# Two layers' one-hot products cut into 64-column halves of the TensorE array

**Trace summary.** One profiled execution on the slowest core, in us unless ns is written; L12 is line 12 of the kernel. 1 busy time (PEld: TensorE's weight loads), 2 busy tenths in 40 slices (PEclk: granted clock), 3 DMA queues, 4 the chain that ended last, 5 costly groups with the idle time before them and its releaser, 6 DMA issues. The chain is left out here.

```text
span 7625.5 us, 142560 instructions
## 1 busy us (share of the span) xinstructions
PE 6712.5 (88%) x40064; PEld 5245.1 (69%) x40296; DVE 4552.1 (60%) x17372; ACT 2224.3 (29%) x4883; POOL 5904.4 (77%) x4715
## 2 busy tenths in 40 slices
PE   5888998998898998998898898989799997899995
PEld 4777877777787877877787787876455555455554
DVE  5777777777777777633333333326666664666666
ACT  2222222222222222222222222225333334333334
POOL 5888888888888888888888888874688885678876
PEclk7777777777777777767766767768899997999996
DMA  5333333333333333322222222223333334333234
GB/s 133 34 34 35 34 34 35 33 35 35 34 35 34 34 35 35 33 28 28 27 27 27 28 27 27 27 24 121 82 76 73 75 74 64 79 76 75 74 75 70
DMA packets 718022, 374.05 MB, mean 49 GB/s; under 512 B 550672, under 2 KB 668197, under 8 KB 717459
## 3 DMA queue, kind: packets, MB, share of 16 engines
q0 software_dynamic: 319648, 158.18, 20.8%
q1 hardware_dynamic: 395649, 210.89, 10.8%
q10 hardware_dynamic: 2482, 2.00, 0.1%
HBM read 289.60 MB, written 81.09 MB: 49 GB/s over the span
## 5 line engine op out<-in xcount | busy, mean ns | idle before, releaser
L666 POOL DMA_INDIRECT future<-sbuf,sidx x1564 | 2487.5, 1590 | 485.3 <-issue 457.9
L652 POOL DMA_INDIRECT gbuf<-in_x_dram,gidx x1564 | 1590.7, 1017 | 484.0 <-issue 469.2
L1574 PE MATMUL bank<-at_dst,rows 128*128 128x512 bf16 x3136 | 1201.6, 383 | 13.8 <-ACT rows L1539 1.3
L1572 PE MATMUL bank<-at_dst,rows 128*128 128x512 bf16 x2904 | 1115.5, 384 | 0.0
L1539 ACT CAST rows<-bank 128x384 bf16<-128x384 f32 x1568 | 749.6, 478 | 1227.6 <-PE bank L1558 1226.8
L1423 POOL DMA_INDIRECT gb<-x,nidx x640 | 789.5, 1234 | 246.8 <-issue 142.9
L1423 POOL DMA_INDIRECT gb<-h,nidx x640 | 788.9, 1233 | 239.9 <-issue 144.8
L1461 DVE TENSOR_SCALAR at_dst<-iota,metaf 128x512 bf16<-128x512 f16 x3136 | 941.2, 352 | 3.3 <-PE bank L1574 1.6
L978 PEld LDWEIGHTS bank<-w1pe,featT 96*128 96x128 f32 x3128 | 722.6, 269 | 305.8 <-issue 305.3
L979 PE MATMUL bank<-w1px,srcT 65*128 65x128 f32 x3128 | 815.7, 354 | 0.0
L978 PE MATMUL bank<-w1pe,featT 96*128 96x128 f32 x3128 | 815.7, 354 | 0.0
(11 more groups left out here) (260 smaller groups left out, 11113.6 us busy)
## 6 DMA issues: line engine op xcount, KB each, us to landing
laneb<-lanes SPq DMA_DIRECT2D x448, 224.0 KB
gbuf<-in_x_dram,gidx POOLq DMA_INDIRECT x1564
comb<-in_edge_attr_dram SPq DMA_DIRECT2D x391, 64.0 KB
future<-sbuf,sidx POOLq DMA_INDIRECT x1564, 3.2
blkb<-blkrow SPq DMA_DIRECT2D x240, 98.0 KB
future<-zero POOLq DMA_DIRECT2D x16, 800.0 KB, 17.9
fut<-future SPq DMA_DIRECT2D x100, 125.0 KB
gb<-x,nidx POOLq DMA_INDIRECT x644, 2.9
```

What stands on the lines that cost most here:

```text
L652: pool.indirect_dma_start(out=gbuf[:, b, q, :], out_offset=None, in_=x[:, :], in_offset=bass.IndirectOffsetOnAxis(ap=gidx[:, b, q:q + 1], ...
L666: pool.indirect_dma_start(out=future[q][:, :], out_offset=bass.IndirectOffsetOnAxis(ap=sidx[:, b, q:q + 1], axis=0), in_=sbuf[:, b, q, :], ...
L1572: pe.matmul(psHM[i % 2][:, :], rows16[:, j % AR, t % 2, 0:2 * D], at_dst[:, t % DR, :], start=(b == 0), stop=(b == BLOCKS - 1))
L1574: pe.matmul(psL[i % 2][:, :], rows16[:, j % AR, t % 2, 2 * D:4 * D], at_dst[:, t % DR, :], start=(b == 0), stop=(b == BLOCKS - 1)).then_in ...
```

**Starting point.**

| What | Value |
|---|---|
| median of three runs | 7638.08 us (7635.99 to 7638.25) |
| the profiled execution: its own time is its span | 7625.5 us |
| gathers of layer 1, first to last start | 5374.3 to 6365.7 us |
| gathers of layer 2, first to last start | 6506.9 to 7494.0 us |
| in the stretch 5600 to 6000 us: TensorE, VectorE, ScalarE, GpSimd busy | 376.29, 265.27, 156.62, 321.06 us |
| in that stretch: GpSimd's instructions, granted TensorE clock | 260, 0.99 |
| `apply` products (L1572, L1574) in both layers | 3136 blocks, two products each, 128x512 |
| gathers (L1423), each layer | 640, 1234 ns on average |

**Reference program.**

```python
def _sage_layer(x, src, dst, deg_inv, Wl, bl, Wr):
    n = x.shape[0]
    agg = jax.ops.segment_sum(x[src], dst, num_segments=n) * deg_inv
    h = agg @ Wl.T + bl + x @ Wr.T
    norm = jnp.maximum(jnp.linalg.norm(h, axis=-1, keepdims=True), EPS)
    return jax.nn.relu(h / norm)
h = _sage_layer(x, src, dst, deg_inv, Wl0, bl0, Wr0)
h = _sage_layer(h, src, dst, deg_inv, Wl1, bl1, Wr1)
```

**Change tried.** The products of `apply` had 128 columns of weights (the high and middle pieces side by side) and then again 128 (the low piece and 64 columns of zeros), each over the 512 destinations, so that a block took two products into two PSUM banks. Now each of the three pieces is a product of 64 columns. The pieces of the even block go to PSUM rows 0 to 63, those of the odd block to rows 64 to 127 of the same bank, in turn, so that two blocks take six products. The zero padding is gone, a super-block's end has two additions of 512 columns in place of three, and the products signal once for two blocks in place of once for each.

```diff
-        ADDS = POOLG + 3
+        ADDS = POOLG + 2
-            rows16 = tmp(f"rows16{layer}", [P, AR, 2, 4 * D], BF16)
+            rows16 = tmp(f"rows16{layer}", [P, AR, 2, PW], BF16)
...
-            psHM = bank[2:4]
-            psL = bank[4:6]
+            psHalves = bank[2:4]
...
                     def destinations(t):
                         if t >= DR:
-                            dve.wait_ge(t_ap, t - DR + 1)
+                            dve.wait_ge(t_ap, (t - DR) // 2 + 1)
...
                     def add_dense(i):
-                        dve.wait_ge(t_ap, BLOCKS * i + BLOCKS)
-                        add_window(at, psL[i % 2][0:D, :], SPAN, i, POOLG)
-                        add_window(at, psHM[i % 2][0:D, :], SPAN, i, POOLG + 1)
+                        dve.wait_ge(t_ap, BLOCKS // 2 * (i + 1))
+                        add_window(at, psHalves[i % 2][0:D, :], SPAN, i, POOLG)
                         dve.wait_ge(t_ms, i + 2)
-                        add_window(at, midsum[:, :], SPAN, i, POOLG + 2)
+                        add_window(at, upper[:, :], SPAN, i, POOLG + 1)
...
-                        pe.matmul(psHM[i % 2][:, :], rows16[:, j % AR, t % 2, 0:2 * D], at_dst[:, t % DR, :],
-                                  start=(b == 0), stop=(b == BLOCKS - 1))
-                        pe.matmul(psL[i % 2][:, :], rows16[:, j % AR, t % 2, 2 * D:4 * D], at_dst[:, t % DR, :],
-                                  start=(b == 0), stop=(b == BLOCKS - 1)).then_inc(t_ap, 1)
+                        for k in range(XPCS):
+                            for half in range(2):
+                                t = 2 * j + half
+                                b = t % BLOCKS
+                                last = pe.matmul(psHalves[i % 2][half * D:(half + 1) * D, :],
+                                                 rows16[:, j % AR, half, k * D:(k + 1) * D], at_dst[:, t % DR, :],
+                                                 start=(b < 2 and k == 0), stop=(b >= BLOCKS - 2 and k == XPCS - 1))
+                        last.then_inc(t_ap, 1)
...
                         if j >= 1:
+                            apply(j - 1)
                             for t in (2 * j - 2, 2 * j - 1):
-                                apply(t)
                                 for m in range(POOLG):
                                     if turn(t, TAKE, m) is not None:
                                         sums(turn(t, TAKE, m), m)
```

More of the change, by code:

```diff
@@ L1348, in build @@
             at_dst = tmp(f"at_dst{layer}", [P, DR, SPAN], BF16)
-            rows16 = tmp(f"rows16{layer}", [P, AR, 2, 4 * D], BF16)
+            rows16 = tmp(f"rows16{layer}", [P, AR, 2, PW], BF16)
             metaf = tmp(f"metaf{layer}", [P, BLOCKS])
-            midsum = tmp(f"midsum{layer}", [D, SPAN])
+            upper = tmp(f"upper{layer}", [D, SPAN])
             frm = (x1, h1)[layer]
@@ L1376, in build @@
             t_cp = lsem("cp")
-            t_pad = lsem("pad")
             t_src = lsem("src")
@@ L1438, in _ @@
                     dve.tensor_scalar(base[:, 0:PEG], base0[:, 0:PEG], -float(W), None, ALU.add)
-                    dve.memset(rows16[:, :, :, PW:4 * D], 0.0).then_inc(t_pad, 1)
                     for c in range(BLOCKS // XB):
@@ L1533, in middle @@
                         act.wait_ge(t_acc, ADDS * i + ADDS)
-                        act.wait_ge(t_ap, BLOCKS * i + BLOCKS)
-                        act.copy(midsum[:, :], psHM[i % 2][D:2 * D, :]).then_inc(t_ms, 1)
+                        act.wait_ge(t_ap, BLOCKS // 2 * (i + 1))
+                        act.copy(upper[:, :], psHalves[i % 2][D:2 * D, :]).then_inc(t_ms, 1)
                     for j in range(STEPS // 2):
                         act.wait_ge(t_A, 2 * j + 2)
-                        act.copy(rows16[:, j % AR, :, 0:PW],
+                        act.copy(rows16[:, j % AR, :, :],
                                  psA[j % AR][:, 0:2 * PW].rearrange("p (h k) -> p h k", h=2)).then_inc(t_cp, 1)
@@ L1559, in rows_of, with apply @@
                                   pieces[:, b, :], start=True, stop=True).then_inc(t_A, 1)
[L1561 to L1569, removed]
+                    def apply(j):
+                        i = 2 * j // BLOCKS
+                        pe.wait_ge(t_cp, j + 1)
+                        pe.wait_ge(t_at, 2 * j + 2)
+                        if 2 * j % BLOCKS == 0 and i >= 2:
                             pe.wait_ge(t_acc, ADDS * (i - 1) + ADDS - 1)
                             pe.wait_ge(t_ms, i)
-                        pe.matmul(psHM[i % 2][:, :], rows16[:, j % AR, t % 2, 0:2 * D], at_dst[:, t % DR, :],
-                                  start=(b == 0), stop=(b == BLOCKS - 1))
-                        pe.matmul(psL[i % 2][:, :], rows16[:, j % AR, t % 2, 2 * D:4 * D], at_dst[:, t % DR, :],
-                                  start=(b == 0), stop=(b == BLOCKS - 1)).then_inc(t_ap, 1)
+                        for k in range(XPCS):
[6 more added lines that the diff above has]
+                        last.then_inc(t_ap, 1)
                     def sums(i, m):
```

**Predicted.** The prediction took TensorE and GpSimd as full in the layers, with GpSimd setting the pace; 22 us for dropped additions and some 26 us where TensorE led gave 7638 - 48 = 7590 us, between 7470 and 7760.

**Outcome.** Change in run time: -0.52%.

| | before | after |
|---|---|---|
| median of nine runs | 7638.25 us (7616.15 to 7659.79) | 7604.24 us (7587.33 to 7640.89) |
| ratio to before | | 0.9948, 95% interval 0.9934 to 0.9962 |
| profiled execution, span | 7625.5 us | 7585.4 us |
| layer 1, TensorE's first to last product | 5373.2 to 6373.2: 1000.1 us | 5395.5 to 6371.2: 975.7 us |
| layer 2 | 6505.8 to 7502.7: 996.9 us | 6503.7 to 7463.4: 959.7 us |

The kernel became 0.52% faster, 29 to 50 us by the interval. In the two profiled executions the layers are 62 us shorter, and the stretch ahead of layer 1, whose code is the same, is 22 us longer; over all profiles of this study layer 1 begins somewhere between 5373 and 5397 us.

The account below looks back on a forecast made before the run.

Parts of the forecast that it names:

- GpSimd sets the pace of the layers: In a layer, 640 gathers at 1.234 + 0.30 us are 982 us, the whole stretch; most of TensorE's gain stays off the path.
- the two terms that made up the 48 us of gain: 22 us for 32 additions that go, and some 26 us from stretches where TensorE led.
- The halves overlap: In a pair of blocks, six narrower products were assumed to take the time of three: 0.215 us less.
- 337 us that TensorE was to save: On TensorE in the layers: 0.215 us less for a pair, over 1568 pairs, if both array halves work at once.
- a pause at each meeting of full-width and half-width products: On TensorE, twice in a pair, at most 0.38 - 0.215 us each: 520 us lost, ending near 7720 us; chance 0.15.
- 1.234 us for a gather: On GpSimd in the layers: time counted for each of 640 gathers, plus 0.30 us between them, 982 us a layer.
- 26 us from stretches where TensorE led: In the layers, the part of TensorE's saving that was to shorten the run, some 26 us.
- The dropped addition: In the layers: 32 additions of 0.7 us go, counted as 22 us of gain.
- gathers of 2.9 us beside VectorE's one-hot work: On GpSimd: undisturbed gathers take 0.95 us and stretch to 2.9 us while VectorE makes one-hot matrices back to back.

**Why the prediction was right in its size, and what it missed.**

It was to be 7590 us, faster, and the kernel took 7604 us (7638 before). The direction and the size held, and that GpSimd sets the pace of the layers held too. But neither of the two terms that made up the 48 us of gain is what the runs show, so that the nearness of the size is luck.

**The halves overlap: right.** The prediction assumed that the lower and upper half of the array work at once and save one 512-column slot, 0.215 us, in each pair of blocks. In the trace the upper product starts 3 ns behind the lower one, and the next two 0.215 to 0.24 us later. The Trainium skill's "TensorEngine Tiling (Array Packing)", Key Properties, says that tiles run in parallel; the trace agrees.

**Where the saving went: named as a rival, but not as the likeliest case.** The prediction let GpSimd swallow most of 337 us that TensorE was to save, and gave a pause at each meeting of full-width and half-width products a chance of 0.15. The pause is real. Alternating widths with the old 128-column `apply` products kept took 1.256 us for a pair where 1.028 were usual: 0.228 us for two changes of width. With every product of the layers in halves, and a quarter of the gathers, a pair took 0.813 us, which is 1.028 less the saved slot of 0.215, and the changed kernel's pair takes 1.040 us, again 0.227 more. So an ordinary pair is 0.012 us slower than before, and TensorE had little to pass on. The weight loads show what is late: between products of one width a load starts 0.08 to 0.21 us ahead of its product, behind a change of width 2 to 4 ns ahead (medians of the changed kernel), and a load takes 0.10 to 0.11 us, about what a change costs. The Trainium skill's "TensorEngine Tiling (Array Packing)", Key Properties, says that a change of tiling mode drains TensorE; the traces agree that each change of width costs time, 0.11 us, but do not show whether the array is empty in it. The rival's own size was too high: it took 0.165 us a change, the part of a product that sticks out behind the start of the next.

**The measured gain is gathers that stretched less.** This is the main cause of the gain, and no term of the prediction: it reckoned with 1.234 us for a gather and named no change of it. GpSimd issues gather after gather in both kernels. Over both layers 1578 us of gathers and 402 us between them make up 1980 of the 1997 us before, and 1503 and 415 us make up 1918 of the 1935 us after. So the 62 us by which the two profiled layers are shorter are 75 us less of gathers and 13 us more between them. The prediction's 26 us from stretches where TensorE led have little room: before, GpSimd waited beyond its usual 0.3 us only 8 times, 12 us in all. The timed difference is 29 to 50 us; the profiled executions differ by 40 us, because the unchanged stretch ahead of the layers came out 22 us longer in the one after.

**TensorE's own program became shorter too, by the pairs that are followed by `sums`.** This is read by sorting the pairs of the two profiled layers (distance from one pair's first `rows_of` product to the next pair's):

| pairs of blocks (two ends of each layer not counted) | count | before, median | after, median | before, sum | after, sum |
|---|---|---|---|---|---|
| without `sums` | 1244 | 1.028 us | 1.040 us | 1305.9 us | 1325.3 us |
| with `sums` behind them | 318 | 1.743 us | 1.501 us | 679.7 us | 597.0 us |

The products of `sums` always had 64 columns of weights. So the kernel before paid for two changes of width at each of them, and its timeline shows the first: 0.30 us from the last `apply` product (L1574) to `sums` (L1584), where products of one width follow each other at 0.22.

```profile
5799.32 0.38 PE L1574 MATMUL bank<-at_dst,rows 128*128 128x512 bf16 x1
...
5799.62 0.68 PE L1584 MATMUL bank<-oneh,gb 128*64 128x64 f32 x8
...
5800.24 0.39 PE L1572 MATMUL bank<-at_dst,rows 128*128 128x512 bf16 x1
```

In the changed kernel `apply` and `sums` have the same width, and `sums` follows at 0.21 us (median) although the type still changes from bf16 to f32. A pair with `sums` has two changes as before and keeps the whole saving: 0.242 us x 318 = 77 us. The ordinary pairs give back 0.012 us x 1244 = 15 us. By the medians TensorE's program is 1833 us before and 1771 us after, 62 us less. With a quarter of the gathers the changed kernel's pairs do add up to 1773 us, so this is what TensorE needs when nothing holds it up. That these 62 us are as many as the layers lost does not show that they are the cause: with all products in halves TensorE's program was shorter still, and the layers became longer.

**The dropped addition: counted at 22 us, and that term fell.** Taking one addition out of the kernel before made it 26 us faster, but putting one back into the changed kernel left its whole gain of 0.52% in place. The gain does not need the shorter end of a super-block. Why the addition counts in one kernel and not in the other stays open.

**GpSimd at its limit: right.** With the pauses removed as well (all products in halves, 0.81 us a pair), the kernel took 7724 us, slower than before, and TensorE waited 419 us for gathered rows in place of 104; gathers and the time between them made up 2016 of the layers' 2032 us. With a quarter of the gathers the same products took 7079 us, and with the pauses back in 7426 us. So the pauses are worth 347 us of run time when gathers are few and less than nothing when there are all: the layers stand at a balance, where a shortening of TensorE's program by some 345 us (0.22 us x 1568 pairs) can't be used, while its lengthening by 357 us (the old products with alternating widths) costs 177.

**Why gathers stretch.** The prediction read gathers of 2.9 us beside VectorE's one-hot work. The kernel before has a clear case:

```profile
5812.60 3.38 POOL L1423 DMA_INDIRECT gb<-x,nidx  x1 [0.31 <-issue]
5816.29 1.08 POOL L1423 DMA_INDIRECT gb<-x,nidx  x1 [0.30 <-issue]
```

```profile
5812.55 0.41 DVE L1472 TENSOR_TENSOR oneh<-window,rel 128x256 f32<-128x256 f32 x1
5812.89 0.44 DVE L1454 TENSOR_SCALAR at_src<-laneb,lane 128x896 bf16<-128x896 f16 x1
5813.25 1.91 DVE L1461 TENSOR_SCALAR at_dst<-iota,metaf 128x512 bf16<-128x512 f16 x7
5815.83 0.45 DVE L1454 TENSOR_SCALAR at_src<-laneb,lane 128x896 bf16<-128x896 f16 x1 [0.67 <-PE bank L1558]
```

VectorE works without a break from 5812.55 to 5815.16, then idles for 0.67 us; the gather, which takes 0.95 us by itself, ends at 5815.98, 0.8 us after the break began. It is not a single case: of the gathers over 1.5 us, 149 of 200 before and 146 of 156 after end 0.79 to 0.87 us behind the end of one of VectorE's one-hot operations. The Trainium skill's "SBUF — State Buffer", SBUF: two separate sides, says that GpSimd can't write a gather's descriptors while VectorE, in an operation of a two-port mode, holds the port pair that both share; the trace agrees in the order of events, and no run shows the mode of these operations. Over both layers the gathers' time beyond their median of 0.952 us fell from 360 us before to 284 us, and rose to 394 us with all products in halves. Two runs changed VectorE's work by one addition in each super-block: in their one profile each, gathers took 20 us less with an addition less in the kernel before (1558 us) and 20 us more with it put back into the changed one (1523 us). That is a part of the 75 us at most; what made up the rest, and why gathers grew with all products in halves, is not settled.

**What to carry to other kernels.**

Packing 64-column products into both halves of the array pays by the slots that it saves, less the changes of width that it adds; count both for one round of the loop, here 0.216 us saved against 0.228 us paid, before looking at anything else. The price can be read before the change is made, wherever a trace already has a narrow product behind a wide one. And when a second engine issues work without a pause, its own busy time and gaps give the time of the stretch (here 1918 of 1935 us), and a saving on the first must be tried with that engine relieved, as a quarter of the gathers did here, to tell a saving that does not exist from one that is hidden.

**What the runs showed of the hardware.**

- Two 64-column products over different halves of the array, each with its own 512 moving columns, start 3 ns apart and repeat every 0.215 us (0.237 for the first after a change of width). The weight load of one took 109 ns, against 98 ns for 128 columns.
- Two changes of width in a round of products cost 0.228 us at a granted clock of 0.98 to 1.00 (2.4 GHz nearly throughout), the same whether the long products or the short ones were the narrow ones. A change of type alone, bf16 to f32 at one width, cost nothing (0.213 us from `apply` to `sums`, against 0.309 with the width changing too).
- The kernel with all products in halves had a granted clock of 0.92 over layer 1, back and forth between 2.4 and 1.2 GHz, with TensorE busy for 806 of 1014 us in stretches cut by waits for gathers. The same products with a quarter of the gathers had 1.00:

```profile
5380.00:6394.00 1014.00, 805.73 (x9120) 621.25 (x9118) 637.83 (x2171) 384.09 (x800) 803.73 (x640) 0.92 0.35 72
```

  Its `apply` products took 406 ns on average, against 381 ns with the clock at 1.00.
